# Joined attention scores, a deeper attention pipeline, and stage ends with early loads and late sends

**Profiler page.** How to read it: one execution, slowest core, us unless ns; L and a number is a source line. 1 busy time by engine, 2 the same in 40 slices (tenths; PEclk the granted TensorE clock), 3 DMA queues, 4 the chain that set the end, 5 groups by cost and what they waited for, 6 DMA issues and landing times. The chain is left out here.

```text
span 3155.6 us, 54327 instructions
## 1 busy us (share of the span) xinstructions
PE 2858.2 (91%) x16976; PEld 2264.3 (72%) x16992; DVE 2343.5 (74%) x4219; ACT 1762.2 (56%) x3333; POOL 2186.9 (69%) x1405
## 2 busy tenths in 40 slices
PE   6899989999899898999965999997999995999998
PEld 3566656666566665666655999997777774999998
DVE  3898889889898898888983666665566664666675
ACT  4776767667676677666743545543333333455453
POOL 3889988988889888899875656653244434566564
PEclk8999999999999999999987999999999997999999
DMA  5131221112211221112225554542222222545452
GB/s 160 67 116 56 83 76 63 51 61 83 73 51 50 77 83 70 42 56 76 76 111 169 120 118 123 121 109 54 68 94 91 95 92 94 121 120 121 111 125 40
DMA packets 192660, 281.60 MB, mean 89 GB/s; under 512 B 35943, under 2 KB 164622, under 8 KB 184264
## 3 DMA queue, kind: packets, MB, share of 16 engines
q1 hardware_dynamic: 157128, 236.31, 22.9%
q0 software_dynamic: 35328, 42.76, 7.6%
HBM read 197.28 MB, written 94.72 MB: 93 GB/s over the span
## 5 line engine op out<-in xcount | busy, mean ns | idle before, releaser
L627 POOL TENSOR_TENSOR dbu<-du,bb 128x1024 f32<-128x1024 f32 x512 | 1197.4, 2361 | 66.1 <-DVE hs L780 62.9
L780 DVE TENSOR_TENSOR_SCAN hs<-da,dbu 128x1024 f32<-128x1024 f32 x512 | 1145.5, 2275 | 48.8 <-POOL dbu L627 20.6
L715 ACT ACTIVATE da<-delta 128x512 f32<-128x512 f32 x1024 | 571.5, 595 | 272.5 <-DVE hs L780 252.0
L885 PEld LDWEIGHTS yT<-ident,hs 128*128 128x128 f32 x4096 | 495.2, 148 | 164.0 <-issue 113.9
L885 PE MATMUL yT<-ident,hs 128*128 128x128 f32 x4096 | 546.5, 286 | 29.0 <-DVE hs L780 28.8
L1399 POOL TENSOR_TENSOR ffn_w_lo<-ffn_w,ffn_w_hi 128x512 fp32r<-128x512 f32 x240 | 325.1, 1380 | 100.5 <-ACT ffn_w_hi L1394 100.4
L1479 PE MATMUL ffn_ybank<-ffn_w_hi,ffn_hT_hi 128*128 128x256 f32 x1280 | 364.4, 285 | 0.7 <-DVE ffn_hT_lo L1467 0.7
L1481 PE MATMUL ffn_ybank<-ffn_w_hi,ffn_hT_lo 128*128 128x256 f32 x1280 | 359.4, 281 | 0.0
L1480 PE MATMUL ffn_ybank<-ffn_w_lo,ffn_hT_hi 128*128 128x256 f32 x1280 | 359.1, 281 | 0.0
L1445 PE MATMUL ffn_hbank<-ffn_rowsT_hi,ffn_w_hi 128*128 128x320 f32 x1024 | 339.0, 331 | 3.8 <-DVE ffn_rowsT_lo L1433 2.3
L1456 ACT ACTIVATE ffn_hT_hi<-ffn_hbank,ffn_b 128x320 fp32r<-128x320 f32 x512 | 268.9, 526 | 113.1 <-PE ffn_hbank L1447 113.1
(11 more groups left out here) (242 smaller groups left out, 5226.4 us busy)
## 6 DMA issues: line engine op xcount, KB each, us to landing
bb<-b_rows SPq DMA_DIRECT2D x64, 1024.0 KB, 4.6
ffn_w<-L_ffn_W SPq DMA_DIRECT2D x60, 1024.0 KB, 6.5
slots<-empty SPq DMA_DIRECT2D x40, 530.0 KB, 6.9
ffn_rows<-slots SPq DMA_DIRECT2D x32, 662.5 KB, 4.9
a_x<-x_after_mamba SPq DMA_DIRECT2D x32, 512.0 KB, 5.8
xt<-L_attn_a_x SPq DMA_DIRECT2D x16, 512.0 KB, 4.1
x<-L_attn_a_x SPq DMA_DIRECT2D x16, 512.0 KB, 4.0
x_after_mamba<-x SPq DMA_DIRECT2D x16, 512.0 KB, 2.9
```

Source lines behind the costliest of these rows:

```text
L627: pool.tensor_tensor(dbu[:, s % DEEP], du[:, dt, :].unsqueeze(1).to_broadcast([P, SN, T]), bb[:, q * SN:(q + 1) * SN, :], ALU.mult).then_i ...
L715: ins = act.activation(da[:, s % 2, i, :], delta[:, par, dt, :], ACT.Exp, scale=-float(q * SN + i + 1))
L780: dve.tensor_tensor_scan(flat[0], flat[1], flat[2], 0.0, ALU.mult, ALU.add).then_inc(scanned.sem, 1)
L885: mm = pe.matmul(yT[:, j * P:(j + 1) * P], hs[:, s % DEEP, i, j * P:(j + 1) * P], k.ident[:], start=False, stop=(q == QS - 1 and i == SN - ...
```

**Timings so far.**

| | before |
|---|---|
| time, median of 3 (lowest, highest) | 3157.81 us (3155.26, 3159.54) |
| the profiled execution's own time | 3157.39 us |
| its span | 3155.6 us |
| TensorE busy | 2858.2 us, 91% |
| VectorE busy | 2343.5 us, 74% |
| ScalarE busy | 1762.2 us, 56% |
| GpSimd busy | 2186.9 us, 69% |
| mean granted TensorE clock | 0.954 of full speed |

**Reference program.**

```python
x = x + mamba(layernorm(x))      # scan over 512 steps, 512 channels, 16 states
x = x + moe(layernorm(x))        # softmax(x @ Wr), top 2; relu(rows @ W1 + b1) @ W2 + b2
x = x + attention(layernorm(x))  # q = x w_q, k = x w_k, v = x w_v; softmax(causal(q k^T / 16)) v
x = x + moe(layernorm(x))
```

**Modification.**

- Attention: w_q and w_k are joined once into w_q w_k^T. A row then has one product G of that matrix with the turned input in place of Q and K, and its scores are G against the turned input itself, as three split products of high and low parts. The causal mask is added to the diagonal block alone.
- Attention order: the jobs of a row are spread over more turns (two more turns in all), both normalisations take the form that the state-space stage uses (statistics on VectorE, power on GpSimd, applied on ScalarE), and GpSimd's eight sends of a row are placed elsewhere in the turns.
- Stage ends: the last row's eight sends move from the end of the state-space and attention stages into the first turn of the expert stage behind; the first expert's 640 rows are loaded before the stage ahead has ended; the first attention inputs are loaded at the end of the first expert stage.
- State-space stage: many jobs of a turn move to another of its 32 steps on all engines, and the order of the ring's jobs follows.

The diff, cut to its core. The moved steps of ScalarE, VectorE and TensorE in the state-space stage (of the kind of the GpSimd ones shown), the ScalarE and VectorE orders in the attention, and declarations are left out.

```diff
-RING_JOBS = ("G3", "Z0", "U2", "T0", "O0", "T1", "U3", "I0", "O1", "I1", "G0", "Z1", "I2", "I3", "S", "RT0", "RT1",
-             "DA0", "DA1", "DA2", "DA3", "G1", "RL", "U0", "Z2", "U1", "G2", "Z3", "RP", "-")
-MM_JOBS = ("G3", "Z0", "U2", "T0", "O0", "T1", "U3", "I0", "I1", "O1", "G0", "Z1", "I2", "I3", "S", "RT0", "RT1",
-           "DA0", "DA1", "DA2", "DA3", "G1", "RL", "U0", "Z2", "U1", "G2", "Z3", "RP")
-ACT_JOBS = ("U2", "T0", "T1", "U3", "S", "RT0", "RT1", "DA0", "DA1", "DA2", "DA3", "U0", "U1")
-DVE_JOBS = ("G3", "Z0", "O0", "I0", "O1", "G0", "I1", "Z1", "I2", "I3", "G1", "RL", "Z2", "G2", "RP", "Z3")
+RING_JOBS = ("G3", "Z0", "U2", "O0", "T0", "T1", "U3", "I0", "I1", "O1", "G0", "Z1", "I2", "I3", "S", "RT0", "RT1",
+             "DA0", "DA1", "DA2", "DA3", "G1", "RL", "U0", "Z2", "U1", "G2", "RP", "Z3", "-")
+MM_JOBS = ("G3", "Z0", "U2", "O0", "T0", "T1", "U3", "I0", "I1", "O1", "G0", "Z1", "I2", "I3", "RT0", "RT1", "S",
+           "DA0", "DA1", "DA2", "DA3", "G1", "RL", "U0", "Z2", "U1", "G2", "RP", "Z3")
+ACT_JOBS = ("U2", "T0", "T1", "U3", "RT0", "S", "RT1", "DA0", "DA1", "DA2", "DA3", "U0", "U1")
+DVE_JOBS = ("G3", "Z0", "O0", "I0", "I1", "O1", "G0", "Z1", "I2", "I3", "G1", "RL", "Z2", "G2", "RP", "Z3")
...
+def load_first_rows(sp, k, w, nth):
+
+    sp.wait_ge(k.sent[nth - 1], 16 * NT * K * HALF)
+    slots = (k.slots1, k.slots2)[nth - 1]
+    sp.dma_start(k.first_rows[:], slots[0:ROWS].rearrange("(r p) c -> p r c", p=P)).then_inc(k.rows_ld, 16)
+    sp.dma_start(k.first_b2[:], w["b2"][0].partition_broadcast(P)).then_inc(k.rows_ld, 16)
+
+
+def send_last(pool, k, nth):
+
+    for n in range(NT * K):
+        pool.indirect_dma_start(
+            (k.slots1, k.slots2)[nth - 1], bass.IndirectOffsetOnAxis(ap=k.last_send[:, n:n + 1], axis=0),
+            k.last_xn[:, n // K, :], None, bounds_check=SLOTS - 1, oob_is_err=False).then_inc(k.sent[nth - 1], 16)
...
-                        if s == 17 and has_first(turn + 1):
+                        if s == 16 and has_late(turn):
+                            prompt_rstd(pool, r.norm, turn - 2)
+                        if s == 22 and has_first(turn + 1):
                             prompt_rstd(pool, norm, turn + 1)
-                        if s == 17 and has_late(turn):
-                            prompt_rstd(pool, r.norm, turn - 2)
                         if s == 26 and has_first(turn):
                             softplus(pool, turn, par, 0)
-                        if s == 28 and has_first(turn):
+                        if s == 30 and has_first(turn):
                             softplus(pool, turn, par, 1)
-                        if s == 29 and has_first(turn):
                             softplus(pool, turn, par, 2)
-                        if s == 30 and has_first(turn):
+                        if s == 31 and has_first(turn):
                             softplus(pool, turn, par, 3)
...
                 turns(pool, one_turn)
-                for n in range(NT * K):
-                    route_send(pool, r, B - 1, n)
-                pool.wait_ge(r.sent.sem, r.sent.at(B - 1, 16 * NT * K))
+                pool.wait_ge(r.sent.sem, r.sent.at(B - 2, 16 * NT * K))

...
         def load_attention(sp):

             sp.wait_ge(w_lo.sem, w_lo.at(0, 2 * WP))
+            sp.wait_ge(added.sem, added.at(E - 1, 16 * NR))
+            for row in range(2):
+                sp.dma_start(k.att_x[:, row], k.x1[row].rearrange("(j p) c -> p j c", p=P)).then_inc(k.att_x_ld, 16)
             for raw, n in zip(k.att_raw, ("w_q", "w_k", "w_v")):
                 sp.dma_start(raw, w[n].rearrange("(k p) n -> p k n", p=P)).then_inc(k.att_ld, 16)
...
+        def turns(eng, one_turn, lead=0):
+            for turn in range(2 * lead):
+                one_turn(turn, turn // 2, turn % 2, 0, turn)
...
                 def one_turn(turn, pair, par, half, e):
                     take_parts(pool, turn, pair, par, e)
+                    if isinstance(turn, int) and turn == 0:
+                        send_last(pool, k, nth)
                     if not last(turn):
                         for piece in range(2 * WP):
                             weight_low(pool, turn + 1, 1 - par, piece)
                     add(pool, turn, par)
...
-A_RING = (("P1", 1), ("P2", 1), ("P3", 1), ("O0", 1), ("O1", 1), ("O2", 1), ("O3", 1), ("T0", 0), ("T1", 0),
-          ("Q0", 0), ("Q1", 0), ("K0", 0), ("K1", 0), ("RT0", 1), ("RT1", 1), ("S0", 0), ("S1", 0), ("RL", 1),
-          ("S2", 0), ("S3", 0), ("RP", 1), ("P0", 0), ("V0", 0), ("V1", 0))
-A_ACT = (("V1", 1), ("P1", 1), ("P2", 1), ("P3", 1), ("Q0", 0), ("Q1", 0), ("K0", 0), ("K1", 0), ("RT0", 1),
-         ("RT1", 1), ("S0", 0), ("S1", 0), ("S2", 0), ("V0", 0), ("S3", 0), ("P0", 0))
-A_DVE = (("O0", 1), ("O1", 1), ("O2", 1), ("O3", 1), ("T0", 0), ("T1", 0), ("RL", 1), ("RP", 1))
-A_LAST, A_STEADY = 2, 4
+A_RING = (("T0", 1), ("P1", 2), ("O0", 2), ("RT1", 3), ("T1", 1), ("P2", 2), ("O1", 2), ("P3", 2), ("O2", 2),
+          ("O3", 2), ("RL", 3), ("G0", 1), ("G1", 1), ("V0", 1), (None, 0), ("V1", 1), ("RP", 3), (None, 0),
+          ("S0", 1), ("S1", 1), ("S2", 1), ("RT0", 2), ("P0", 1), ("S3", 1))
+A_ACT = (("S2", 2), ("P1", 2), ("S3", 2), ("P2", 2), ("RT1", 3), ("P3", 2), ("V0", 1), ("V1", 1), ("S0", 1),
+         ("S1", 1), ("P0", 1), ("RT0", 2))
+A_DVE = (("T0", 1), ("O0", 2), ("O1", 2), ("T1", 1), ("O2", 2), ("O3", 2), ("RL", 3), ("G0", 1), ("G1", 1), ("RP", 3))
...
+        def weights_turned(pe):
+
+            pe.wait_ge(k.att_ld, 48)
+            for bank, tile in ((q_bank, wq), (k_bank, wk)):
+                for m in range(NC):
+                    for c in range(NC):
+                        mm = pe.transpose(bank[:, m * C + c * P:m * C + (c + 1) * P], tile[:, c, m * P:(m + 1) * P], k.ident[:])
+                mm.then_inc(w_turned, 1)
+
+        def weights_joined(pe):
+
+            pe.wait_ge(w_copied, 2)
+            for c in range(NC):
+                for m in range(NC):
+                    mm = pe.matmul(qk_bank[:, c * C:(c + 1) * C], wqT[:, m, c * P:(c + 1) * P], wkT[:, m, :],
+                                   start=(m == 0), stop=(m == NC - 1))
+            mm.then_inc(w_joined, 1)
+
+        def weights_copied(act):
+            act.wait_ge(k.att_ld, 48)
+            act.activation(wv_hi[:], wv, ACT.Copy).then_inc(w_hi, 1)
+            for n, (dst, bank) in enumerate(((wqT, q_bank), (wkT, k_bank))):
+                act.wait_ge(w_turned, n + 1)
+                act.activation(dst[:].rearrange("p m c -> p (m c)"), bank, ACT.Copy).then_inc(w_copied, 1)
+            act.wait_ge(w_joined, 1)
+            act.activation(wqk_hi[:].rearrange("p k c -> p (k c)"), qk_bank, ACT.Copy).then_inc(w_hi, 1)
+
+        def weights_low(dve):
+            dve.wait_ge(w_hi, 2)
+            dve.tensor_tensor(wqk_lo[:].rearrange("p k c -> p (k c)"), qk_bank,
+                              wqk_hi[:].rearrange("p k c -> p (k c)").bitcast(F32), ALU.subtract).then_inc(w_lo, 1)
+            dve.tensor_tensor(wv_lo[:], wv, wv_hi[:].bitcast(F32), ALU.subtract).then_inc(w_lo, 1)
+
+        def take_norm(act, row, par):
+            wait_product(act, row - 1, "T1")
+            prompt_apply(act, norm, x2[:, par], xn, row)
+
+        def route_apply(act, row, par):
+            act.wait_ge(r.sent.sem, r.sent.at(row - 2, 16 * NT * K))
+            prompt_apply(act, r.norm, x3[:, par], r.xn[par][:, :, 0:C], row)
+
...
+        def join(pe, row, par, m):
+            bank = job_bank(pe, row, f"G{m}")
             wait_taken(pe, row, "T1")
-            high, low = {"Q": (wq_hi, wq_lo), "K": (wk_hi, wk_lo)}[which]
+            if m == 0 and isinstance(row, int) and row == 0:
+                pe.wait_ge(w_lo, 2)
             for c in range(NC):
                 ws = slice(m * P, (m + 1) * P)
-                pe.matmul(bank, high[:, c, ws], xnT_hi[:, par, c, :], start=(c == 0), stop=False)
-                pe.matmul(bank, high[:, c, ws], xnT_lo[:, par, c, :], start=False, stop=False)
-                mm = pe.matmul(bank, low[:, c, ws], xnT_hi[:, par, c, :], start=False, stop=(c == NC - 1))
+                pe.matmul(bank, wqk_hi[:, c, ws], xnT_hi[:, par, c, :], start=(c == 0), stop=False)
+                pe.matmul(bank, wqk_hi[:, c, ws], xnT_lo[:, par, c, :], start=False, stop=False)
+                mm = pe.matmul(bank, wqk_lo[:, c, ws], xnT_hi[:, par, c, :], start=False, stop=(c == NC - 1))
             mm.then_inc(ring_mm.sem, 1)

...
         def scores(pe, row, par, i):
-            bank, ks = job_bank(pe, row, f"S{i}"), slice(0, (i + 1) * P)
-            wait_taken(pe, row, "K1")
-            pe.matmul(bank[:, ks], k.identb[:], k.future[:, T - (i + 1) * P:], start=True, stop=False)
+
+            bank, ks, ts = job_bank(pe, row, f"S{i}"), slice(0, max(i + 1, 2) * P), slice(i * P, (i + 1) * P)
+            wait_taken(pe, row, "G1")
+            pe.matmul(bank[:, ts], k.identb[:], k.future[:, T - P:], start=True, stop=False, skip_group_check=True)
```

(182 more changed lines are left out.)

346 lines of the change are left out of this document (161 added, 185 removed).

**Effect.** The kernel now needs 4.1% less time.

The changed kernel takes 3026.26 us (median of 4 runs, 3023.63 to 3027.0) against 3156.53 us of the kernel before beside it: a ratio of 0.9589, 95% interval 0.9571 to 0.9608. It is 130 us faster; the profiled spans differ by 3155.6 - 3024.0 = 131.6 us.

A forecast was written before the change was run, and what follows sets the result against it. TensorE was taken to bound the attention stage; 75 us from its rows, 28 from stage ends and 15 from the state-space stage, less 9 of costs, made 109 us: about 3049 us, 3005 to 3095 eight times in ten.

The forecast's parts named there:

- shorter attention rows: Attention stage, bounded by TensorE: each of 16 rows gets 4.7 us shorter, from 26.2 us, 75 us in all.
- the stage ends: Two gaps of 20 us with TensorE nearly idle: loading early and sending late return some 14 us each, 28 us.
- the state-space stage: GpSimd's 44.7 us of waiting for the step sizes softplus needs: new places give back a third, 15 us.
- costs: Extra turns, joining the weights, and sends ahead of weight splitting in the first expert turn: 9 us against the gains.
- the products: Attention row on TensorE: the 12 K products, paced at 0.23 us, are removed, 2.8 us less a row.
- cheaper scores: Attention row: scores go from plain f32, 4.6 us, to three split products, 3.8 us: 0.8 us less.
- the wait for the low half of the turned input: TensorE's one wait in each attention row, 1.7 us: turning the input one job apart should hide it.
- the slow products behind it: Slow-clock products after the attention row's wait, 0.43 us apart: part of them should be hidden, no separate size given.
- new dependencies: Attention row: G to its split and deeper stages cost something, so 4.7 us is taken instead of 5.2.
- The strongest way to end slower: State-space order, VectorE and GpSimd handing over steps: loses 7 us a row over 16 rows, 112 us; 3165 us. Slower overall: 0.03.
- the sends in the first expert turn: Eight sends ahead of the weight splitting in the first expert turn cost some 4 us.
- two more turns and the joining of the weights: The two extra turns and the joining of the weights cost some 5 us net.

**Why the prediction was right, and where it was wrong.**

The forecast was 3049 us, within 3005 to 3095; measured were 3026.3. It rested on four terms: 75 us from shorter attention rows, 28 from the stage ends, 15 from the state-space stage, and 9 of costs. The attention gave 101.2 us and the stage ends 34.8, both more than forecast; the state-space stage gave 3.0 net, far less. That these errors partly cancel is luck.

**The main cause.** TensorE is the limit of an attention row before and after, and the row fell from 25.5 to 19.2 us; of the 131.6 us between the spans, 101.2 lie between the attention's first and last product, and 15 rows of 6.3 us are 94 of these. Two things made most of it, and each was tried by putting it back. Twelve products fewer a row: with the twelve of G issued twice, the kernel took 3067.0 us and the row 21.85. And an order that never leaves TensorE without work: with both input transposes back right ahead of the product that needs them, it took 3089.8 us and the row 23.9. The second price is larger than what the order had gained, since the lower clock behind the wait then came in every steady row, and in the kernel before in five of 15; the two prices are no split of the 101.2 us.

**The attention rows: right in kind, too small in size.** The forecast added 2.8 us for the products, 0.8 for cheaper scores and 1.7 for the wait for the low half of the turned input, gave no figure for the slow products behind it, and took off half a microsecond for new dependencies: 4.7 us a row. Measured were 6.3. The products gave 2.6 (what issuing them again cost) and the wait 1.65. The scores gave 0.6 (4.9 to 4.3 us a row by the pace of their products in the two traces; they were not put back). The clock gave some 0.5: in the kernel before, five of 15 rows have a stretch at a granted clock of 0.50 behind the wait and take 26.2 to 26.3 us, the quickest row without one 24.74, so 1.5 x 5 / 15 (the first row, which starts at 0.50 in both kernels, is left aside). The row of 26.2 us that the forecast read was one of the five. Shorter waits of TensorE for the two normalised inputs, 3.5 us in all, were another 0.2; the new form of the normalisations was not tried alone. The deduction was the wrong step: TensorE met no wait in a steady row of the new order. The last 0.7 us a row were not split further. TensorE's first products of two neighbouring rows of the kernel before: the quickest row lies between them, and the forecast's row of 26.2 us starts at the second:

```profile
2289.45 0.47 PE L1851 MATMUL a_ring<-a_xnT_hi,a_wq_hi 128*128 128x512 f32 x1 [1.67 <-DVE a_xnT_lo L1758]
2314.19 0.50 PE L1851 MATMUL a_ring<-a_xnT_hi,a_wq_hi 128*128 128x512 f32 x1 [1.72 <-DVE a_xnT_lo L1758]
```

**The stage ends: right, a little low.** The forecast was 28 us. The gaps ahead of the expert stages shrank by 18.9 and 15.9 us, and the sends took some 3 us back inside these stages. With sends and loads put back at both ends, the kernel took 3053.9 us, 27.6 more. This run prices the two moves together; neither was tried alone.

**The state-space stage: a wrong mechanism, and far too large.** The forecast let GpSimd's 44.7 us of waiting for the step sizes shrink by a third. It stayed (42.8 us), and a row of that stage keeps its length: from state step 64 to 448 it takes 1202.6 us before and 1200.1 after, 12 rows of 100 us. The waits were only moved, from the state inputs (53.7 to 20.1 us) to a normalisation (10.6 to 49.7). The stage's last output product does end 12.5 us sooner, but 7.3 of these are there by state step 64; the first state step starts at 52.3 us instead of 58.8. GpSimd's timeline, the kernel before and then the changed one:

```profile
58.79 11.61 POOL L627 TENSOR_TENSOR dbu<-du,bb 128x1024 f32<-128x1024 f32 x5
```

```profile
52.33 11.79 POOL L546 TENSOR_TENSOR dbu<-du,bb 128x1024 f32<-128x1024 f32 x5
```

And 9.5 of the 12.5 us were lost again just ahead of the expert stage: the last row's normalised input goes into the buffer that the row before it is still being sent from, and those sends had not landed yet. ScalarE's timeline in the changed kernel shows what it waited for:

```profile
1665.88 2.07 ACT L147 ACTIVATE last_xn<-x,r_norm_shift,r_norm_rstd 128x256 f32<-128x256 f32 x4 [24.61 <-DMA slots<-last_xn,last_send]
```

The loss belongs to the state-space order and not to the late sends of the last row. With the old order of that stage alone put back, this stretch took 17.6 us as in the kernel before, and the kernel 3032.2 us, 6.0 more. With the sends and loads put back instead, the stretch stayed at 27.1 us. The strongest way to end slower that was named, a state-space row 7 us longer, did not come; its sum is a little off too (3049 and 112 make 3161 us, not 3165).

**The costs: right in the sum, not term by term.** The forecast was 9 us, 4 of them for the sends in the first expert turn and 5 for two more turns and the joining of the weights. The stretches that grew add up to 7.3 us. The sends took 3.1 of them (1.8 and 1.3 us, by putting them back). No cost of the turns shows: the stretch ahead of the attention's first transposes is 20.0 us for 19.6, and from the last row's first product to the last router product it is 35.5 us for 41.7. Whether the joining and the early input load cancel in the former was not tried. Another 3.4 us, by which the second expert stage grew, stay unexplained.

**What to carry to other kernels.**

When one in-order engine sets the length of a row, count its work and its waits apart, and price both by what they leave behind: a wait of 1.7 us can cost more than itself through the clock. A product that another engine must split before the next one uses it wants some independent job between, and one job placed well may cover two waits. A gain ahead of a stage's end reaches the end only if the buffers, sends and loads that end wait for come sooner too.

**What the hardware showed that was not expected.**

The same wait of 1.7 us a row cost very different amounts. In the kernel before, with 25.5 us a row, the granted clock was 0.97 (2250 to 2450 us); five rows of 15 had products at the lower clock, which made such a row some 1.5 us longer, 0.5 us a row on average. In the new order with the wait put back it was 0.85: from the fourth on, every row had them and took 23.9 us, while the second, with the wait and a granted clock of 1.00, took 21.0. Against the same rows of the changed kernel (19.3 and 19.0 us) that is 2.0 us for the wait and some 2.6 for the clock. With the wait filled by products that compute nothing, the granted clock was 1.00, and the row got 1.8 us shorter than with the bare wait although it had eight products more. At the lower clock products of 512 columns start 0.43 us apart, at the higher 0.23. Why the clock fell in fewer rows of the kernel before, and for a shorter time, is open.

The Trainium skill (TensorE: Matmul & The Clock Gate, section "A second HAM failure mode: psum-queue depth-cycling") tells of a kernel in which short idle times between groups of matmuls make the clock swing between its two levels. The two traces with the wait bare and filled agree: 0.85 and 1.00.

GpSimd's indirect sends stalled near the loads of the first expert's weights. At the end of the state-space stage of the changed kernel the second of eight sends follows the first after 8.59 us without work that the profile can name; later ones follow after 0.30. With the old state-space order the first send starts later behind the issue of the loads (6.3 and 6.5 us, not 2.4), and the gap is shorter: 3.56 us in the kernel before, 3.52 with that order put back. In these three kernels (before, after, and with the old order put back) the second send starts 10.9, 12.0 and 11.0 us after the first of the two 1 MB loads was issued. GpSimd's timeline in the changed kernel:

```profile
1641.95 1.04 POOL L285 DMA_INDIRECT slots<-last_xn,last_send  x1 [10.08 <-DVE last_send L275]
1651.58 0.98 POOL L285 DMA_INDIRECT slots<-last_xn,last_send  x1 [8.59 <-issue]
1652.87 0.97 POOL L285 DMA_INDIRECT slots<-last_xn,last_send  x1 [0.30 <-issue]
```

That the loads cause it was not tried. The stall delays the sends that the last row's normalised input waits for, so it is where the 9.5 us lost ahead of the first expert stage began.
